# Two duos transposed before the silu, H and tanh(H) accumulated in PSUM, and the inverse root made by GpSimd

## The edit

Duos 0 and 2 are now transposed first: H and tanh(H) each go through transposes that accumulate in one PSUM tile, the silu reads the transposed sum and writes the transposed tile, which the linear part takes directly; a second transpose turns it back for the statistics alone. Duos 1 and 3 are summed by VectorE as duos 1 and 2 were, and transposed and copied after the silu. The inverse root is made on GpSimd by two operations, a scale and a power with exponent -0.5. ScalarE scales the results of graphs 3 and 7 instead of 3 and 5. The addition of the bias to x1 moves on GpSimd into steps 1 to 4.

```diff
-BY_ACT = (3, 5)
-SUM_BY_DVE = (1, 2)
-SUM_BY_PE = (0, 3)
+BY_ACT = (3, 7)
+SUM_BY_DVE = (1, 3)
+TURNED_FIRST = (0, 2)
...
+            def make_root(n, w):
+                pool.wait_ge(stats_ready[w], (n + 1) * PER_WAVE)
+                nc.gpsimd.tensor_scalar(spread[:, w], moment(w, 2), P * EPS, 1.0 / (P * ROOT_FACTORS[factor_of(n)] ** 2),
+                                        ALU.add, ALU.mult).then_inc(spread_ready[w], 1)
+                pool.wait_ge(spread_ready[w], n + 1)
+                nc.gpsimd.tensor_tensor(root[:, w], spread[:, w], minus_half[:], ALU.pow).then_inc(root_ready[w], 1)
+
+            make_root(0, 0)
             pool.wait_ge(adj_loaded[1], 16)
             nc.gpsimd.tensor_copy(adj_b[:, PER_WAVE:], adj_in[:, PER_WAVE:]).then_inc(adj_cast[1], 1)
+            make_root(0, 1)
...
+            make_root(1, 0)
+            make_root(1, 1)
...
             for i in range(STEPS):
+                for w in range(WAVES):
+                    make_root(FIRST_STEP + i, w)
                 for g in BY_ACT:
                     add_bias(i, g)
+                if 1 <= i <= DUOS:
+                    x1_with_bias(i - 1)
...
             def silu(i, j):
                 act.wait_ge(sum_ready[j], i + 1)
-                source = u_ps[j] if j in SUM_BY_PE else U[:, j]
-                nc.scalar.activation(G[:, j], source, ACT.Silu, scale=1.0 / HSCALE).then_inc(silu_ready[j], 1)
+                turned_first = j in TURNED_FIRST
+                nc.scalar.activation(g_t[:, j] if turned_first else G[:, j], u_ps[j] if turned_first else U[:, j],
+                                     ACT.Silu, scale=1.0 / HSCALE).then_inc(silu_ready[j], 1)
...
             for i in range(STEPS):
-                for stage in (tanh, silu, copy_gt):
-                    for j in range(DUOS):
-                        stage(i, j)
+                for j in range(DUOS):
+                    tanh(i, j)
+                for j in range(DUOS):
+                    silu(i, j)
+                for j in SUM_BY_DVE:
+                    copy_gt(i, j)
                 for g in BY_ACT:
                     scaled_result(i, g)
...
             def g_stats(i, j):
-                dve.wait_ge(silu_ready[j], i + 1)
-                statistics(j, G)
+                if j in TURNED_FIRST:
+                    dve.wait_ge(turned[j], i + 1)
+                    statistics(j, gt_ps[j])
+                else:
+                    dve.wait_ge(silu_ready[j], i + 1)
+                    statistics(j, G[:, j])
...
-                g_stats(i, 0)
-                g_stats(i, 1)
-                g_stats(i, 2)
-                root_step(n, 0, 0)
-                g_stats(i, 3)
-
-                for k in range(3):
-                    root_step(n, 0, k + 1)
-                    root_step(n, 1, k)
-                result(i, 1)
-                root_step(n, 1, 3)
-                for g in (0, 2, 4, 7, 6):
+                for j in range(DUOS):
+                    g_stats(i, j)
+                for g in (1, 0, 2, 5, 4, 6):
                     result(i, g)
...
-            def h_plus_tanh(i, j):
+            def turned_sum(i, j):
 
                 pe.wait_ge(h_ready[j], i + 1)
-                if i > 0:
-                    pe.wait_ge(gt_ready[j], i)
-                nc.tensor.matmul(u_ps[j], ident[:], H[:, j], start=True, stop=False)
+                for e in range(DUO):
+                    nc.tensor.matmul(u_ps[j][:, e], H[:, j, e], ident[:], is_transpose=True, start=(e == 0),
+                                     stop=False, skip_group_check=True)
                 if i == 0 and j == 0:
                     warm_up(WARM_BEFORE_STEPS)
                 pe.wait_ge(tanh_ready[j], i + 1)
-                nc.tensor.matmul(u_ps[j], ident[:], T[:, j], start=False, stop=True).then_inc(sum_ready[j], 1)
+                for e in range(DUO):
+                    last = nc.tensor.matmul(u_ps[j][:, e], T[:, j, e], ident[:], is_transpose=True, start=False,
+                                            stop=(e == DUO - 1), skip_group_check=True)
+                last.then_inc(sum_ready[j], 1)
 
             def turn(i, j):
                 pe.wait_ge(silu_ready[j], i + 1)
+                source = g_t if j in TURNED_FIRST else G
                 for e in range(DUO):
-                    last = nc.tensor.transpose(gt_ps[j][:, e], G[:, j, e], ident[:])
+                    last = nc.tensor.transpose(gt_ps[j][:, e], source[:, j, e], ident[:])
                 last.then_inc(turned[j], 1)
 
             def linear(i, j):
-                pe.wait_ge(gt_ready[j], i + 1)
+                if j in TURNED_FIRST:
+                    pe.wait_ge(silu_ready[j], i + 1)
+                else:
+                    pe.wait_ge(gt_ready[j], i + 1)
...
             for i in range(STEPS):
-                for j in SUM_BY_PE:
-                    h_plus_tanh(i, j)
-                for stage in (turn, linear):
-                    for j in range(DUOS):
-                        stage(i, j)
+                for j in TURNED_FIRST:
+                    turned_sum(i, j)
+                for j in range(DUOS):
+                    turn(i, j)
+                for j in range(DUOS):
+                    linear(i, j)
```

More of the change, by code:

```diff
@@ L52 @@
 HSCALE = 100.0
[L63 to L69, removed]
 FIRST_STEP = 2
@@ L80, in factor_of @@
     return 3 if n == LAST_ROOT else min(n, FIRST_STEP)
-def root_ops(n):
-    return ROOT_OPS * (n + 1)
 WARM_AT_START = 11
 WARM_BEFORE_STEPS = 10
-BY_ACT = (3, 5)
-SUM_BY_DVE = (1, 2)
-SUM_BY_PE = (0, 3)
+BY_ACT = (3, 7)
+SUM_BY_DVE = (1, 3)
+TURNED_FIRST = (0, 2)
 N_WEIGHT_DMAS = 5
@@ L156, in build, with moment @@
         st = sb("st", [P, DUOS, 6])
[L157 to L160, removed]
+        spread = sb("spread", [P, WAVES, WAVE])
+        minus_half = sb("minus_half", [P, WAVE])
+        root = sb("root", [P, WAVES, WAVE])
         mean_r = sb("mean_r", [P, WAVES, WAVE])
-        def blocks(t):
-            return t.rearrange("p (g k) -> p g k", k=BLOCK)
+        def moment(w, k):
+            v = st[:, w * PER_WAVE:(w + 1) * PER_WAVE, :].rearrange("p j (g k) -> p (j g) k", k=3)
+            return v[:, :, k]
         def root_of(g):
-            at = (g % WAVE) * BLOCK + ROOT_AT
-            return root[:, g // WAVE, at:at + 1]
+            return root[:, g // WAVE, g % WAVE:g % WAVE + 1]
         ps = ctx.enter_context(nc.psum_tensor("ps", [P, 8, BANK], FP32))
@@ L200, in build @@
         zeroed = sem("zeroed")
-        scan_ready = sem("scan_ready")
         gw_scaled = sem("gw_scaled")
@@ L224, in build @@
         stats_ready = sems("stats_ready", WAVES)
-        root_op = sems("root_op", WAVES)
+        spread_ready = sems("spread_ready", WAVES)
+        root_ready = sems("root_ready", WAVES)
         h_ready = sems("h_ready", DUOS)
@@ L272, in _ @@
             nc.gpsimd.memset(ident[:], 0.0).then_inc(zeroed, 1)
-            nc.gpsimd.memset(factors_terms[:], 0.0).then_inc(zeroed, 1)
-            nc.gpsimd.memset(coefs[:], 0.0).then_inc(zeroed, 1)
-            pool.wait_ge(zeroed, 3)
+            nc.gpsimd.memset(minus_half[:], -0.5).then_inc(zeroed, 1)
+            pool.wait_ge(zeroed, 2)
             nc.gpsimd.affine_select(out=ident[:], in_=ident[:], compare_op=ALU.not_equal, fill=1.0, base=0,
                                     pattern=[[-1, P]], channel_multiplier=1).then_inc(ident_ready, 1)
[L279 to L285, removed]
+            def make_root(n, w):
[5 more added lines that the diff above has]
+            make_root(0, 0)
             pool.wait_ge(adj_loaded[1], 16)
             nc.gpsimd.tensor_copy(adj_b[:, PER_WAVE:], adj_in[:, PER_WAVE:]).then_inc(adj_cast[1], 1)
+            make_root(0, 1)
             def with_bias(j):
@@ L302, in _, with x1_with_bias @@
                 with_bias(j)
-            pool.wait_ge(b_raw_ready, 1)
-            for j in range(DUOS):
+            make_root(1, 0)
+            make_root(1, 1)
+            def x1_with_bias(j):
+                pool.wait_ge(b_raw_ready, 1)
                 pool.wait_ge(x1_ready[j], 1)
@@ L380, in scaled_result @@
                 act.wait_ge(mm_ready[j], i + 1)
-                act.wait_ge(root_op[w], root_ops(FIRST_STEP + i))
+                act.wait_ge(root_ready[w], FIRST_STEP + i + 1)
                 nc.scalar.activation(V[:, j, e], result_ps(g), ACT.Copy, scale=root_of(g)).then_inc(scaled[g], 1)
             for i in range(STEPS):
-                for stage in (tanh, silu, copy_gt):
-                    for j in range(DUOS):
-                        stage(i, j)
+                for j in range(DUOS):
[4 more added lines that the diff above has]
+                    copy_gt(i, j)
                 for g in BY_ACT:
@@ L396, in _, with statistics @@
             nc.vector.memset(zeros[:], 0.0).then_inc(zeros_ready, 1)
-            def statistics(j, src):
-                nc.vector.bn_stats(st[:, j], src[:, j].rearrange("p g c -> p c g")).then_inc(
+            def statistics(j, values):
```

(27 more changed lines are left out.)

## What the kernel has to compute

```python
x = x + gnn(layernorm(x), adj, weight, bias)      # 4 relations, masks of adj
def step(h):
    h = h + 0.01 * tanh(h)
    h = h * sigmoid(h)                            # silu
    h = layernorm(h, ln_w, ln_b)
    return einsum("bsc,dc->bsd", h, W) + b
h = layernorm(x)
for _ in range(30):
    h = step(h)
x = x + h
```

## The kernel as it stood

| | |
|---|---|
| time, median of 3 runs | 177.14 us (176.79 to 177.47) |
| profiled execution, slowest core (2): span from first to last instruction | 175.6 us (the record has no time of its own for this execution beside the three above) |
| spans of the eight cores | 171.8 to 175.6 us |
| granted TensorE clock, by core | 0.980 to 1.000 |
| busy: TensorE matmul / VectorE / ScalarE / GpSimd | 164.3 / 158.1 / 140.4 / 36.0 us |
| from 60 to 120 us: TensorE matmul / VectorE / ScalarE / GpSimd | 59.87 / 57.92 / 53.56 / 10.80 us |

### Profiler output for the unedited kernel

How to read it: one execution, slowest core, us unless ns; L and a number is a source line. 1 busy time by engine, 2 the same in 40 slices (tenths; PEclk the granted TensorE clock), 3 DMA queues, 4 the chain that set the end, 5 groups by cost and what they waited for, 6 DMA issues and landing times.

```text
span 175.6 us, 3800 instructions; the slowest of 8 cores (171.8 to 175.6 us)
## 1 busy us (share of the span) xinstructions
PE 164.3 (94%) x1084; PEld 133.9 (76%) x1084; DVE 158.1 (90%) x665; ACT 140.4 (80%) x441; POOL 36.0 (21%) x103
## 2 busy tenths in 40 slices
PE   7687889999999999999999999999999999999970
PEld 7464878878777787888877778888888777787860
DVE  1974999999999999999999999999999999999990
ACT  3593338888899888888889988888888999888860
POOL 4106531211122222222112222222211122222220
PEclk9999999999999999999999999999999999999996
DMA  4710000000000000000000000000000000000003
GB/s 122 204 37 10 6 0 2 0 6 0 2 0 4 0 0 4 0 4 0 0 0 6 0 2 0 4 2 0 0 0 4 2 2 0 4 0 0 2 3 120
DMA packets 1893, 2.41 MB, mean 14 GB/s; under 512 B 208, under 2 KB 1104, under 8 KB 1872
## 3 DMA queue, kind: packets, MB, share of 16 engines
q1 hardware_dynamic: 1872, 2.16, 4.2%
HBM read 1.64 MB, written 0.52 MB: 12 GB/s over the span
## 4 chain that ended last, share of the span: by engine, by line
PE 80%; DVE 6%; DMA 5%; SPq 2%; ACT 2%; issue 1%; POOL 0%; DVEq 0%
PE ps L668 31%; PE ps L657 18%; PE ps L653 15%; PE ps L662 15%; DMA fb_row<-in_L_ffn_b 5%; DVE st L400 2%; ACT T L365 1%; SPq L246 1%; PE ps L609 1%; DVE factors_terms L427 1%; SPq L257 1%; DVE H L509 1%; DVE o_sb L561 1%; DVE root L434 1%; DVE x L499 0%
## 5 line engine op out<-in xcount | busy, mean ns | idle before, releaser
L668 PE MATMUL ps<-w_eff,g_t 128*128 128x128 f32 x480 | 61.2, 281 | 0.0
L668 PEld LDWEIGHTS ps<-w_eff,g_t 128*128 128x128 f32 x480 | 55.8, 192 | 1.9
L314 POOL TENSOR_TENSOR H<-V,b_row 128x128 f32<-128x128 f32 x58 | 26.1, 455 | 116.3 <-ACT V L382 116.3
L561 DVE SCALAR_TENSOR_TENSOR H<-ps,root,b_row 128x128 f32<-128x128 f32 x174 | 49.6, 341 | 0.0
L400 DVE BATCH_NORM_STATS2 st<-G 128x6 f32<-128x256 f32 x120 | 45.1, 424 | 4.4 <-ACT G L370 2.3
L365 ACT ACTIVATE T<-H 128x256 f32<-128x256 f32 x120 | 43.2, 407 | 4.8 <-DVE H L509 3.9
L657 PE MATMUL ps<-T,ident 128*128 128x256 f32 x120 | 41.8, 430 | 0.1
L653 PE MATMUL ps<-H,ident 128*128 128x256 f32 x120 | 38.6, 403 | 0.5 <-DVE H L509 0.5
L374 ACT COPY g_t<-ps 128x256 f32<-128x256 f32 x120 | 35.9, 396 | 0.0
L382 ACT ACTIVATE V<-ps,root 128x128 f32<-128x128 f32 x60 | 22.0, 367 | 15.0 <-PE ps L668 12.6
L662 PE MATMUL ps<-ident,G 128*128 128x128 f32 x240 | 32.3, 278 | 0.0
(11 more groups left out here) (49 smaller groups left out, 66.7 us busy)
## 6 DMA issues: line engine op xcount, KB each, us to landing
adj_in<-in_adj SPq DMA_DIRECT2D x2, 256.0 KB, 4.4
out<-o_sb SPq DMA_DIRECT2D x2, 256.0 KB, 3.5
x_in<-in_x SPq DMA_DIRECT2D x2, 128.0 KB, 3.0
x_in<-in_x SPq DMA_DIRECT2D x1, 256.0 KB, 5.1
gw_sb<-in_L_gnn_weight SPq DMA_DIRECT2D x1, 256.0 KB, 5.8
fw_sb<-in_L_ffn_W SPq DMA_DIRECT2D x1, 64.0 KB, 4.8
gb_row<-in_L_gnn_bias SPq DMA_DIRECT2D x1, 64.0 KB, 7.1
lnw_row<-in_L_ffn_ln_w SPq DMA_DIRECT2D x1, 64.0 KB, 8.2
```

Source lines behind the costliest of these rows:

```text
L314: nc.gpsimd.tensor_tensor((o_sb if final else H)[:, j, e], V[:, j, e], x1b[:, j, e] if final else b_row[:], ALU.add).then_inc(biased[g], 1)
L561: done = stt(out=(o_sb if final else H)[:, j, e], in0=result_ps(g), scalar=root_of(g), in1=x1b[:, j, e] if final else b_row[:], op0=ALU.mu ...
L668: last = nc.tensor.matmul(result_ps(j * DUO + e), g_t[:, j, e], w_eff[:], start=True, stop=True)
```

## Measured

Slower: a run takes 18.8% more time than it did.

The changed kernel takes 210.51 us (median of 4 runs, 210.28 to 210.9) where the kernel before takes 177.24 us on the same chip: a ratio of 1.188, 95% interval 1.183 to 1.192. It is 33 us slower, in the direction that was forecast and 21 us above the forecast, outside its range.

What follows compares the result with a forecast made beforehand. The prediction took the loop through all linears and ScalarE's graph 7 to bound each step, 5.3 us against 4.85: 177.1 + 13.5 - 0.7 (start) + 0.3 (tail) = 190, rounded down to 189.5 us, range 183 to 197.

Steps and rivals of the forecast that it cites:

- ScalarE's wait for the last linear: Loop through ScalarE: the next tanh waits for graph 7's scaled result behind all linears; 5.3 us a step against 4.85.
- a slow power on GpSimd: Upward risk in the inverse root on GpSimd: 195 us or more; no length and no separate chance given.
- Tanh to last silu: First part of the step's loop, from first tanh to last silu: 2.62 us.
- the linears: Sixteen linear passes on TensorE in the step's loop, after the last duo's two transposes (0.27 us): 2.04 us.
- TensorE's work: TensorE's work in a step, with identity products gone and eight one-pass transposes added: falls to near 4.2 us.
- The start: Before the first steps, the second wave's root has fewer operations: gives back some 0.7 us.
- The tail: End of the kernel, with GpSimd's add behind graph 7: costs about 0.3 us.
- A lower granted clock: Upward risk: clock falls as TensorE idles a fifth of the step; 195 us or more, no separate chance given.

## Review

### Why the prediction was wrong in size and right in direction

**The main cause.** The time rose mainly because each inverse root needs a power on GpSimd of 1.01 us, two of them run one behind the other in every step, and ScalarE's last scaled result, with the next step's tanhs behind it, waits for the second. With the power replaced by a multiplication of 0.20 us in the same place (a wrong root, which serves to measure the time alone) and nothing else changed, the kernel took 181.5 us where it took 210.5 us: without the power's length 29 of the 33 us are gone. Some 2 of the 29 are the granted clock, which was 1.00 in the steps of that kernel and 0.96 in those of the changed one (30 to 170 us).

Put into the old kernel alone, the power made 198.1 us out of 177.5 us, which is 21 us and not 29. The rest up to 210.5 us needs the transposes too: with them the first scale on GpSimd starts 2.98 us after the first tanh, with the power alone 106.72 - 104.11 = 2.61 us after it. These 0.37 us a step (11 us over 30 steps) lie on the same path and count as long as the powers make it the longest.

**The step that failed.** The prediction took ScalarE's wait for the last linear as the longest loop, at 5.3 us, and its sum had no term for the path through the statistics and the inverse root. It named a slow power on GpSimd only as an upward risk of "195 us or more" and gave it no length. The trace before had no power to read a length from; the four-column operations in it took 0.10 us (a memset on GpSimd) to 0.17 us (VectorE). The root loop after reads: first tanh to first scale on GpSimd 106.59 - 103.61 = 2.98 us; scale, power, scale, power with handoffs 109.25 - 106.59 = 2.66; scaled result to the next tanh 0.27. Sum 5.91 us, against 4.85 for TensorE's full step before. Over 30 steps that is +32 us.

The Trainium skill, GPSIMD Engine Reference, section 4.1 (Engine selection), puts elementwise adds, multiplications and maxima on VectorE, GpSimd being about two times slower for two inputs. The traces agree in direction for small plain operations (0.20 us for the four-column multiplication on GpSimd, 0.16 to 0.17 us for four-column VectorE operations), but the power is five times the multiplication on the same engine: a factor of two on VectorE's 0.16 to 0.17 us would give an estimate of 0.34 us at most, not 1.01 us.

**The loop that was forecast exists, but was not the longest.** It runs from the first tanh through the silus, the last transpose and all sixteen linear passes to graph 7's scaled result, as ScalarE works in order. The prediction gave it 5.3 us; with the multiplication in place of the power it is the whole chain, at 5.07 us. Tanh to last silu took 2.49 us where 2.62 was forecast, the linears began at 2.81 and not 2.94 us, and lasted 1.95 and not 2.04 us. So even without the slow power the forecast was 8 us too high (181.5 us measured). In that kernel ScalarE was then given graph 5 instead of graph 7, with the duos assigned as before the change. This brought 9.9 us more (171.7 us): graph 5 waited for twelve linear passes instead of sixteen, which bears the loop out, though the edit moved the duos as well and the share of the graph alone was not measured. In the changed kernel the loop is hidden behind the roots: the same assignment with the powers kept gave 213.5 us.

**What the transposes bring and cost.** TensorE's work did fall, to 4.4 us a step in the kernel with the multiplication (busy 51.8 of 60 us, steps of 5.07 us) from 4.84 us in the kernel before (59.9 of 60 us, steps of 4.85 us); the prediction had 4.2 us. But with the roots left on VectorE the transposes took 188.9 us, 11 us over the kernel before. The step was 5.28 us, and it was VectorE's root for which every scaled result of ScalarE waited; the last linear ended less than 0.2 us before that root. That path starts at the statistics of duos 0 and 2, which can be read only after a second transpose has turned the tile back. So that 188.9 us lies near the forecast of 189.5 us is luck: the forecast was for another kernel and summed up another path.

**Start, end and clock.** The start was forecast to give back 0.7 us. Instead ScalarE's first scaled result comes at 29.8 us instead of 28.3, as three powers lie in the start's chain as well. The tail was forecast at +0.3 us; the span from the last scaled result's start to the end shrank from about 5.9 to 3.5 us, with output transfers that landed in 2.1 instead of 3.5 us. A lower granted clock was a named risk, and played a small part. In the windows of the kernel after:

```profile
95.00:100.00 5.00, 3.70 (x27) 2.67 (x27) 3.11 (x11) 3.11 (x11) 3.08 (x5) 1.00 0.00 0
...
115.00:120.00 5.00, 3.98 (x31) 3.26 (x30) 3.34 (x10) 3.64 (x12) 2.38 (x7) 1.00 0.00 0
...
124.00:128.00 4.00, 3.72 (x22) 3.48 (x20) 2.93 (x10) 1.57 (x5) 2.87 (x6) 0.68 0.00 0
```

(The columns are busy us and instructions of TensorE, its weight load, VectorE, ScalarE and GpSimd, then the granted clock.) From 115 to 120 us TensorE had been busy 80% of the time, with gaps, and from 121 to 124 us 69% (2.07 of 3 us), where the clock begins to fall from 2.4 to 1.2 GHz: it is 0.86 of full speed on average there and 0.68 from 124 to 128 us. From 95 to 100 us TensorE was busy 74% at a clock of 1.00. The step that the lower clock hit lasted 127.81 - 121.33 = 6.48 us instead of 5.91, and its linears 2.88 us instead of 1.95. From ScalarE's first scaled result at 29.8 us to that of the last step at 203.6 us a step is 5.99 us on average, so the clock costs some 0.08 x 29 = 2.3 us, an estimate that puts all of the difference to 5.91 us down to it. The Trainium skill, TensorE: Matmul & The Clock Gate, section "What's actually happening", says the throttled state is the default and activity releases it. The trace agrees as far as it goes: before, with TensorE busy throughout, the clock in the steps was 1.00.

### What to carry to other kernels

Price each function on the engine that is to run it, however few elements it has: one that is not in the old trace has no price there, and a range must hold the case in which it is several times its neighbours. When work is taken off the engine that sets the pace, follow every loop that returns to the next step's start (here through the roots, and through the in-order engine's last item), because the longest of them sets the new step. Hand the in-order engine at the head of the next step those items that are ready earliest: graph 5 instead of 7, with the duos assigned to suit, was worth 9.9 us once nothing longer hid it, and nothing (213.5 us against 210.5) while the powers did.

### What the runs showed of the hardware

- GpSimd's power took 1.013 us for 128x4 and 1.646 us for 128x8 (float32), the multiplication 0.20 us for 128x4. The difference of the two powers is 0.158 us a column, which leaves 0.38 us that does not depend on the columns (worked out from these two sizes alone). I had expected one of a fixed length or a proportional one.
- Transposes of H and of tanh(H) added up in the same PSUM tile, with no visible cost for accumulating: the pair on H took 0.44 us from start to modelled end, as did the pair on tanh(H) and a pair of plain transposes, and the weight load of each took 0.14 to 0.15 us.
- With one power over eight columns TensorE was busy 47.0 of 60 us at a granted clock of 0.87; with graphs and duos as before and the powers kept, 46.7 of 60 us at 0.94; with the multiplication 51.8 of 60 us at 1.00. What sets the clock between these was not tried.
